# Adding the causal mask on VectorE instead of TensorE, and rounding x on ScalarE instead of VectorE

## The chip, the cores and the metric

The kernel runs on one core of a Trainium2 chip. The metric is the device time of one launch in microseconds (us), and of several runs the median. Four compute engines run their own instruction streams and meet only at semaphores: TensorE (PE in the profile), VectorE (DVE), ScalarE (ACT) and GpSimd (POOL). SyncE (SP) issues most of the DMAs.

## The reference

The input x is 128 sequences of 32 tokens with 256 features. The kernel computes one transformer block with a mixture of experts:

```python
x = x + attn(mix1(x))          # mix1: each sequence times a 32x32 matrix chosen by itok_B_0_7
x = x + moe(mix2(x))           # mix2: the same with itok_B_1_198; 16 experts, top 2
# attn, with every linear layer on a normalised and rounded input:
xn = (x - mean) / sqrt(var + eps)
xq = round(xn * 127 / max|xn|) / (127 / max|xn|)
attn = where(causal, q @ k.T / sqrt(16), -inf)   # 16 heads of 16, sequences of 32
out = softmax(attn) @ v ; out = bitlinear(out, wp)
```

What is computed around the change: the scores of 128 tokens (four sequences of 32) and 16 heads are 128 x 512 numbers, one PSUM bank. A key j of the same sequence that comes after the query gets a very negative number added before the softmax.

## The kernel before, in words

The 4096 tokens are 32 tiles of 128 tokens, four tiles to a group, eight groups. The attention half and the routing are one software pipeline written out by hand: a loop of 12 turns (`for it in range(GROUPS + STAGES)`), in which each engine has its own function `iteration(it)`, a fixed list of steps. Turn `it` works at once on four groups: `it` (mix, statistics, rounding of x, projections to q, k, v), `it-1` (scores, softmax, the product with v), `it-2` (rounding of the attention's output, the projection after it, the residual) and `it-3` (second mix, router, ranks; the scatter of its rows follows one turn later). In the first and last turns some of the steps are absent. Scores exist in turns 1 to 8 and the rounding of x in turns 0 to 7. An engine does its steps in the listed order only, so that a step that waits holds back everything listed after it. After the pipeline comes the expert phase, 79 tiles of rows through the experts, and a final sum.

The path of one tile t of scores, before:

- TensorE, `scores(g, t)`: a product of the identity with `causal_b` puts the mask into the bank (L1172, bf16), and 16 small products add q times k (L1176). It then signals `sc_ready`.
- ScalarE, `copy_scores(g, t)` (L632): copies the bank to `sc` in SBUF and signals `sc_copied`, which also frees the bank for the tile after the next.
- VectorE, `row_max(g, t)` (L863): the maximum of each head's 32 scores.
- GpSimd, `sub_max(g, t)` (L482): subtracts it, in place.
- ScalarE, `exp_` (L643); then TensorE transposes (`transpose_p`, L1189), ScalarE copies (`copy_pT`, L654), TensorE multiplies with v (`attend`, L1204) and VectorE normalises (`norm_o`, L872, L874).

The path of x: statistics (L775, L781 to L784), centring on ScalarE (`centre`, L560), the largest absolute value and its reciprocal on VectorE (`largest_x`, L798 to L802, into `mul`), the step sizes (`step_x`, L811 to L814), and `round_x` (L821): four instructions of VectorE, one a tile, that multiply by `mul` and add MAGIC, which rounds. TensorE then transposes (`transpose_x`, L1096) and ScalarE copies the result (`copy_x`, L587).

VectorE's list in a turn, from the middle of the turn: `largest_x`, `step_x`, `round_x`, `row_max(it-1, 0)`, `rivals` (L900, L902), `route` (L909 to L915), `largest_o` (L828), `row_max(it-1, 1)`, `factor_o` (L834, L836), `scale_k(it, 0)` (L853), `choose`, `place` (to L945), `row_max(it-1, 2)`, `scale_k(it, 1)`, `step_o` (L843, L845), `norm_o(it-1, 0)`, `row_max(it-1, 3)`, `residual(it-2, 0)` (L891), `norm_o(it-1, 1)`. Some steps begin with a drain, which lets the engine finish what it has before the next instruction starts.

GpSimd's list in a turn: scatters (L493, two to a tile) of the group of turn it-4, `rstd_x` (L470), `sub_max(it-1, 0)`, `rstd_o` (L476), two more scatters, `sub_max` 1 to 3.

Of the kernel before, what the change touches and what calls it, by code (L numbers as in the profile page):

```python
# [19 lines left out]
P = 128  # L20
BATCH, SEQ, D = 128, 32, 256
TOKENS = BATCH * SEQ
TILES = TOKENS // P
TG = 4
# [4 lines left out]
H, HD = 16, 16  # L29
# [15 lines left out]
MAGIC = 1.5 * 2.0 ** 23  # L45
QMAX = 127.0
NEG = -1e37
# [5 lines left out]
bf16 = mybir.dt.bfloat16  # L53
i32 = mybir.dt.int32
u32 = mybir.dt.uint32
ALU = mybir.AluOpType
ACT = mybir.ActivationFunctionType
# [8 lines left out]
def build_in(ctx, nc, x, sub, cond, w_mix1, wq, wk, wv, wp, w_mix2, w_router, w_gate, w_up, w_down, out):  # L66
    def sb(name, shape, dt=fp32):
        return ctx.enter_context(nc.sbuf_tensor(name, shape, dt))

    def sem(name):  # L70
        return ctx.enter_context(nc.semaphore(name))
# [30 lines left out]
    ident_b = sb("ident_b", [P, P], bf16)  # L102
# [2 lines left out]
    before = sb("before", [P, P], bf16)  # L105
    warm = sb("warm", [P, 1])
    causal = sb("causal", [P, SEQ])
    causal_b = sb("causal_b", [P, SEQ], bf16)
    seen = sb("seen", [P, BT, SEQ])
    own = sb("own", [P, BT])  # L110
    half = sb("half", [P, 2, TG])
# [3 lines left out]
    cen = sb("cen", [P, 2, TG, D])  # L115
# [5 lines left out]
    amax = sb("amax", [P, 2, TG])  # L121
    mul = sb("mul", [P, 2, TG])
# [13 lines left out]
    sc = [sb(f"sc{i}", [P, H, SEQ]) for i in range(2)]  # L136
# [53 lines left out]
    ps_s = [bank[3], bank[4]]  # L190
# [5 lines left out]
    x_in = [sem("x_in0"), sem("x_in1")]  # L196
    const_ok, bdz_ok, vxz_ok, zero0_ok, zero1_ok = [sem(n) for n in ("const_ok", "bdz_ok", "vxz_ok", "zero0_ok", "zero1_ok")]
    wabs_ok, am_sum, am_ok, wT_ps, wT_ok = [sem(n) for n in ("wabs_ok", "am_sum", "am_ok", "wT_ps", "wT_ok")]
    causal_ok = sem("causal_ok")
    y_ready, var_ok, rstd_ok, centred, s1_ok, z1_ok = [sem(n) for n in ("y_ready", "var_ok", "rstd_ok", "centred", "s1_ok", "z1_ok")]  # L200
    o_var_ok, o_rstd_ok, o_centred, mul_ok, sp_ok, z2_ok = [sem(n) for n in ("o_var_ok", "o_rstd_ok", "o_centred", "mul_ok", "sp_ok", "z2_ok")]
    xqT_ready, xqT_copied, srow_ready, srow_copied = [sem(n) for n in ("xqT_ready", "xqT_copied", "srow_ready", "srow_copied")]
# [2 lines left out]
    sc_ready, sc_copied, mx_ok, sub_ok, exp_ok = [sem(n) for n in ("sc_ready", "sc_copied", "mx_ok", "sub_ok", "exp_ok")]  # L205
# [16 lines left out]
    def wait(eng, s, g, per_group, nth, lag=0):  # L222

        if isinstance(g, int) and g < lag:
            return
        eng.wait_ge(s, (g - lag) * per_group + nth)

    def absent(g):

        return not 0 <= g < GROUPS  # L230
# [43 lines left out]
    with nc.Block() as block:  # L274
# [264 lines left out]
        def _(act):  # L539
            a_ = nc.scalar  # L540
# [80 lines left out]
                    last = a_.activation(v_sb[:, t, :, 0:HD], src[:, k * D:(k + 1) * D].rearrange("p (h r) -> p h r", h=H), ACT.Copy, scale=s_v[:, t:t + 1])  # L621
                last.then_inc(v_copied, 1)

            def copy_scores(g, t):
                if absent(g):
                    return
                wait(act, sc_ready, g, TG, t + 1)
                if t >= 2:
                    wait(act, exp_ok, g, TG, t - 1)
                else:  # L630
                    wait(act, exp_ok, g, TG, TG + t - 1, lag=1)
                a_.activation(sc[t % 2][:, :, :].rearrange("p h j -> p (h j)"), ps_s[t % 2][:, :], ACT.Copy).then_inc(sc_copied, 1)  # L632

            def exp_(g, t):
                if absent(g):
# [10 lines left out]
            def copy_pT(g, t):  # L646
                if absent(g):
                    return
                wait(act, pT_ready, g, TG, t + 1)
                if t >= 2:  # L650
                    wait(act, o_ready, g, TG, t - 1)
                else:
                    wait(act, o_ready, g, TG, TG + t - 1, lag=1)
                a_.activation(pT[t % 2][:, :, :], ps_pt[:, :].rearrange("p (c i) -> p c i", c=SLOTS), ACT.Copy).then_inc(pT_copied, 1)  # L654
# [24 lines left out]
            def iteration(it):  # L679
                copy_pT(it - 2, 2)  # L680
                exp_(it - 2, 3)
                copy_hT(it - 3, 0)
                copy_pT(it - 2, 3)
                copy_hT(it - 3, 1)
                centre(it, 0)
                centre(it, 1)
                if it == 0:
                    copy_w()
                copy_h(it - 3, 0)
                copy_scores(it - 1, 0)  # L690
                centre_o(it - 2)
                copy_scores(it - 1, 1)
                copy_h(it - 3, 1)
                copy_x(it, 0)
                copy_x(it, 1)
                exp_(it - 1, 0)
                copy_srow(it)
                exp_router(it - 3)
                copy_v(it, 0)
                copy_scores(it - 1, 2)  # L700
                copy_pT(it - 1, 0)
                round_o(it - 2)
                exp_(it - 1, 1)
                copy_q(it, 0)
                copy_o(it - 2, 0)
                copy_o(it - 2, 1)
                copy_scores(it - 1, 3)
                copy_pT(it - 1, 1)
                exp_(it - 1, 2)
                copy_q(it, 1)  # L710
                copy_v(it, 1)
# [31 lines left out]
        def _(dve):  # L743
            v = nc.vector
# [20 lines left out]
            dve.drain()  # L765
            v.tensor_reduce(causal[:, :], seen[:, :, :].rearrange("p b j -> p j b"), AX.X, ALU.add)
            dve.drain()
            v.tensor_scalar(causal_b[:, :], causal[:, :], 1.0, -NEG, ALU.subtract, ALU.mult).then_inc(causal_ok, 1)

            def stats1(g, n):  # L770
                if absent(g):
# [14 lines left out]
            def moments_x(g):  # L786
                if not absent(g):
                    moments(g, 0, var_ok)
# [5 lines left out]
            def largest_x(g):  # L794
                if absent(g):
                    return
                wait(dve, centred, g, 2, 2)
                v.tensor_reduce(amax[:, 0, :], cen[:, 0, :, :], AX.X, ALU.max, apply_absolute_value=True)  # L798
                dve.drain()
                v.tensor_scalar(amax[:, 0, :], amax[:, 0, :], AMAX_MIN, 1.0 / QMAX, ALU.max, ALU.mult)  # L800
                dve.drain()
                v.reciprocal(mul[:, 0, :], amax[:, 0, :])  # L802

            def step_x(g):
                if absent(g):
# [6 lines left out]
                dve.drain()  # L812
                v.tensor_scalar(s_qk[g % 2][:, :], s1, c_qk[:, 0:1], HD ** -0.5, ALU.mult, ALU.mult)
                v.tensor_scalar(s_v[:, :], s1, am[:, 2:3], None, ALU.mult).then_inc(s1_ok, 1)  # L814

            def round_x(g):
                if absent(g):
                    return
                dve.drain()
                for t in range(TG):  # L820
                    last = v.tensor_scalar(cen[:, 0, t, :], cen[:, 0, t, :], mul[:, 0, t:t + 1], MAGIC, ALU.mult, ALU.add)  # L821
                last.then_inc(z1_ok, 1)

            def largest_o(g):
                if absent(g):
# [29 lines left out]
            def row_max(g, t):  # L855
                if absent(g):
                    return
                wait(dve, sc_copied, g, TG, t + 1)
                if t >= 2:
                    wait(dve, sub_ok, g, TG, t - 1)  # L860
                else:
                    wait(dve, sub_ok, g, TG, TG + t - 1, lag=1)
                v.tensor_reduce(mx[t % 2][:, :], sc[t % 2][:, :, :], AX.X, ALU.max).then_inc(mx_ok, 1)  # L863

            def norm_o(g, t):
# [81 lines left out]
            def iteration(it):  # L947
                residual(it - 3, 1)
                stats_o(it - 2, 0)
                stats_o(it - 2, 1)  # L950
                stats1(it, 0)
                stats1(it, 1)
                norm_o(it - 2, 2)
                moments_x(it)
                stats_o(it - 2, 2)
                norm_o(it - 2, 3)
                stats_o(it - 2, 3)
                moments_o(it - 2)
                largest_x(it)
                step_x(it)  # L960
                round_x(it)
                row_max(it - 1, 0)
                rivals(it - 3)
                route(it - 3)
                largest_o(it - 2)
                row_max(it - 1, 1)
                factor_o(it - 2)
                scale_k(it, 0)
                choose(it - 3)
                place(it - 3)  # L970
                row_max(it - 1, 2)
                scale_k(it, 1)
                step_o(it - 2)
                norm_o(it - 1, 0)
                row_max(it - 1, 3)
                residual(it - 2, 0)
                norm_o(it - 1, 1)
# [82 lines left out]
        def _(pe):  # L1060
            t_ = nc.tensor
# [98 lines left out]
            def scores(g, t):  # L1160
                if absent(g):
                    return
                if t == 0:
                    wait(pe, kx_in, g, 16 * HC, 16 * HC)
                    wait(pe, q_copied, g, 2, 2)
                    if g == 0:
                        pe.wait_ge(causal_ok, 1)
                if t >= 2:
                    wait(pe, sc_copied, g, TG, t - 1)
                else:  # L1170
                    wait(pe, sc_copied, g, TG, TG + t - 1, lag=1)
                t_.matmul(ps_s[t % 2][:, :], ident_b[:, :], causal_b[:, :].unsqueeze(1).to_broadcast([P, H, SEQ]), start=True, stop=False, skip_group_check=True)  # L1172
                for c in range(KC):
                    for b in range(BT):
                        cols = slice(t * P + b * SEQ, t * P + (b + 1) * SEQ)
                        last = t_.matmul(ps_s[t % 2][b * SEQ:(b + 1) * SEQ, c * HC * SEQ:(c + 1) * HC * SEQ], qT[g % 2][:, c, cols], kx[g % 2][:, c, :, cols],  # L1176
                                         start=False, stop=True, skip_group_check=True)
                last.then_inc(sc_ready, 1)

            def transpose_p(g, t):  # L1180
# [196 lines left out]
```

## Time and profile before

| | |
|---|---|
| median of 3 runs | 438.31 us (435.69 to 440.52) |
| the profiled execution | 435.76 us, its span in the trace 434.0 us |
| the pipeline of 12 turns | from the start to about 262 us of the span |
| the expert phase and the final sum | from about 266 us to the end |
| mean granted clock of TensorE | 0.899 |
| share of the span busy | PE 75%, DVE 62%, ACT 57%, POOL 49% |

A turn is seen best between the starts of L775, which VectorE runs once a turn. In turns 4 to 7 these lie 24.71 to 25.08 us apart. Busy time is an average of stages with different limits; the pipeline and the expert phase are different regimes, and what concerns the scores lies in the pipeline alone. The times in the rows are microseconds from the start of the span. Where several instructions of one line stand together (x4), the length is from the start of the first to the end of the last.

### The profile page before, as it was taken

How to read it: one execution, taken by the hardware profiler on the slowest of the kernel's cores; microseconds unless marked ns; L12 is line 12 of the kernel's file. 1: busy time of each engine (PE TensorE's matmuls, PEld its weight loads, DVE VectorE, ACT ScalarE, POOL GpSimd, SP SyncE). 2: the span in 40 equal slices, each digit the busy share in tenths (PEclk: the TensorE clock that was granted, in tenths of full speed). 3: DMA queues.
4: the chain of work that ended last, by engine and by line, in shares of the span. 5: the costliest groups of instructions: out<-in, count | busy, mean ns of one | idle time of the engine just before them, and what ended most of it. 6: DMA issues, size and time to landing. Idle time of an engine off the chain costs nothing.

```text
span 434.0 us, 10950 instructions
## 1 busy us (share of the span) xinstructions
PE 324.7 (75%) x3257; PEld 251.5 (58%) x3257; DVE 267.7 (62%) x929; ACT 248.7 (57%) x580; POOL 214.0 (49%) x232
## 2 busy tenths in 40 slices
PE   0444989999999999999985702999799979993000
PEld 0332556768666676767564601989688868992000
DVE  2544487899988989898787381344244433441775
ACT  9144568787886978778766310566466645662000
POOL 3643223126645464654758662366556664764000
PEclk9969899999999999999997755899999998998555
DMA  7614545535636371644656857466546654631999
GB/s 230 173 52 85 125 107 123 120 87 134 160 77 179 92 195 52 151 107 88 180 137 178 240 193 253 111 178 183 153 128 181 173 160 121 181 101 37 369 400 354
DMA packets 76896, 68.87 MB, mean 159 GB/s; under 512 B 41002, under 2 KB 65967, under 8 KB 76720
## 3 DMA queue, kind: packets, MB, share of 16 engines
q1 hardware_dynamic: 65200, 44.03, 41.0%
q0 software_dynamic: 7296, 20.02, 12.4%
q10 hardware_dynamic: 4352, 4.20, 2.8%
q8 instruction: 28, 0.46, 0.5%
q14 instruction: 20, 0.16, 0.1%
HBM read 35.36 MB, written 30.62 MB: 152 GB/s over the span
## 4 chain that ended last, share of the span: by engine, by line
PE 39%; DVE 19%; issue 13%; DMA 7%; POOL 6%; DVEq 6%; SPq 6%; ACT 3%; POOLq 1%; ACTq 0%
PE bank L1338 9%; PE bank L1349 6%; SPq L413 4%; POOL y_d L533 4%; DMA arena<-y_d 3%; PE bank L1331 3%; PE bank L1176 2%; DVE stats L881 2%; SPq L344 2%; PE bank L1125 2%; PE bank L1110 2%; DVE amax L834 2%; PE bank L1240 2%; PE bank L1253 2%; POOL routed L493 2%
## 5 line engine op out<-in xcount | busy, mean ns | idle before, releaser
L533 POOL DMA_INDIRECT y_d<-cen,di x79 | 77.8, 985 | 56.3 <-issue 31.7
L1040 DVE SCALAR_TENSOR_TENSOR kT<-kT,hrow,bank 128x96 f32<-128x96 f32 x79 | 24.8, 314 | 80.7 <-ACT kT L728 79.9
L493 POOL DMA_INDIRECT routed<-hrow,posi x64 | 62.8, 982 | 21.1 <-issue 16.8
L482 POOL TENSOR_TENSOR sc<-sc,mx 128x512 f32<-128x512 f32 x32 | 33.6, 1052 | 73.1 <-DVE mx L863 72.9
L1338 PE MATMUL bank<-arena,qT 128*128 x316 | 67.8, 339 | 0.1
L1338 PEld LDWEIGHTS bank<-arena,qT 128*128 128x128 f32 x316 | 52.2, 199 | 0.6 <-issue 0.5
L1331 PE MATMUL bank<-ident,hrow 128*128 128x128 f32 x158 | 31.9, 286 | 25.2 <-DMA hrow<-routed 19.2
L1349 PE MATMUL bank<-arena,sc 96*128 x158 | 48.3, 389 | 0.0
L723 ACT ACTIVATE qT<-bank 128x256 f32<-128x256 f32 x79 | 29.9, 379 | 26.1 <-PE bank L1331 26.0
L733 ACT ACTIVATE cen<-bank 128x256 f32<-128x256 f32 x79 | 30.4, 384 | 25.3 <-PE bank L1349 24.2
L1331 PEld LDWEIGHTS bank<-ident,hrow 128*128 128x128 f32 x158 | 23.0, 149 | 34.3 <-DMA hrow<-routed 19.5
L1176 PE MATMUL bank<-arena,qT 128*32 128x256 f32 x512 | 35.1, 393 | 0.0
L728 ACT ACTIVATE kT<-bank 128x96 f32<-128x96 f32 x79 | 19.9, 251 | 19.7 <-PE bank L1338 18.1
L654 ACT ACTIVATE pT<-bank 128x512 f32<-128x512 f32 x32 | 19.6, 611 | 12.1 <-PE bank L1189 11.8
L1349 PEld LDWEIGHTS bank<-arena,sc 96*128 96x128 f32 x158 | 24.3, 194 | 3.6 <-issue 0.4
L632 ACT ACTIVATE sc<-bank 128x512 f32<-128x512 f32 x32 | 19.5, 608 | 11.4 <-PE bank L1176 11.4
L863 DVE TENSOR_REDUCE mx<-sc 128x16 f32<-128x512 f32 x32 | 21.7, 680 | 4.4 <-ACT sc L632 4.4
L1204 PE MATMUL bank<-vx,pT 128*32 128x68 f32 x1024 | 21.8, 224 | 2.3 <-DVE cen L874 1.2
L643 ACT ACTIVATE pr<-sc,s_qk 128x512 f32<-128x512 f32 x32 | 23.3, 727 | 0.0
L1204 PEld LDWEIGHTS bank<-vx,pT 128*32 128x32 f32 x1024 | 16.8, 108 | 10.9 <-issue 6.4
L1176 PEld LDWEIGHTS bank<-arena,qT 128*32 128x32 f32 x512 | 13.5, 110 | 15.9 <-issue 10.6
L1344 PE MATMUL bank<-ident,kT 128*96 128x128 f32 x79 | 22.0, 279 | 0.2 <-DVE di L1042 0.2
(169 smaller groups left out, 730.2 us busy)
## 6 DMA issues: line engine op xcount, KB each, us to landing
hrow<-routed SPq DMA_DIRECT2D x79, 129.0 KB, 2.3
arena<-y_d SPq DMA_DIRECT2D x16, 512.0 KB, 12.4
v_d<-v_sb SPq DMA_DIRECT2D x8, 544.0 KB
vx<-v_d SPq DMA_DIRECT2D x32, 136.0 KB
X<-in_x SPq DMA_DIRECT2D x8, 512.0 KB, 3.5
arena<-kT SPq DMA_DIRECT2D x64, 64.0 KB
out_x<-X ACTq DMA_DIRECT2D x16, 256.0 KB, 8.4
arena<-in_L_ffn_gate_w SPq DMA_DIRECT2D x4, 384.0 KB, 3.6
```

What stands on the lines that cost most here:

```text
L482: g_.tensor_tensor(sc[t % 2][:, :, :], sc[t % 2][:, :, :], mx[t % 2][:, :].unsqueeze(2).to_broadcast([P, H, SEQ]), ALU.subtract).then_inc( ...
L493: g_.indirect_dma_start(routed, bass.IndirectOffsetOnAxis(ap=posi[g % 2][:, t, k:k + 1], axis=0), hrow[:, g % 2, t, k, :], None).then_inc( ...
L533: g_.indirect_dma_start(y_d, bass.IndirectOffsetOnAxis(ap=di[:, n:n + 1], axis=0), ye[n], None, bounds_check=Y_ROWS - 1, oob_is_err=False) ...
L643: a_.activation(pr[t % 2][:, :, :, :].rearrange("p c s j -> p s c j"), sc[t % 2][:, :, :].rearrange("p (s c) j -> p s c j", c=SLOTS), ACT. ...
L723: a_.activation(xeT[j % 2], bank[j % 2][:, 0:D].rearrange("p (c t) -> p c t", c=KC), ACT.Copy).then_inc(xeT_copied, 1)
L733: a_.activation(ye[n], bank[6 + n % 2][:, 0:D], ACT.Copy).then_inc(ye_copied, 1)
L1040: v.scalar_tensor_tensor(out=hh[n % 2], in0=sg[n % 2], scalar=xe[n][:, D + 1:D + 2], in1=bank[2 + n % 2][:, F:2 * F], op0=ALU.mult, op1=AL ...
L1176: last = t_.matmul(ps_s[t % 2][b * SEQ:(b + 1) * SEQ, c * HC * SEQ:(c + 1) * HC * SEQ], qT[g % 2][:, c, cols], kx[g % 2][:, c, :, cols], s ...
L1204: last = t_.matmul(o[b * SEQ:(b + 1) * SEQ, :, c, :], pT[t % 2][:, c, b * SEQ:(b + 1) * SEQ], vx[:, t * BT + b, :, c * VW:(c + 1) * VW], s ...
L1331: last = t_.transpose(bank[j % 2][:, c * P:(c + 1) * P], xe[j][:, c * P:(c + 1) * P], ident[:, :])
L1338: last = t_.matmul(bank[2 + n][:, 0:2 * F], xeT[n][:, c, :], gu[:, c, bass.ds(expert[m + LAG - 1], 1), :].rearrange("p o f -> p (o f)"), s ...
L1349: t_.matmul(bank[6 + n][:, 0:D], hhT[n], dw[:, bass.ds(expert[m], 1), :].rearrange("p o d -> p (o d)"), start=True, stop=True).then_inc(ye ...
```

## The change

The mask no longer goes through TensorE. `causal` stays in fp32 and VectorE adds it while it brings the scores from PSUM to SBUF, inside `row_max`; ScalarE's `copy_scores` is gone. `round_x` moves from VectorE to ScalarE, between `centre_o` and `copy_h(it-3, 1)`, with a semaphore `mul_x_ok` that VectorE gives after the reciprocal. The waits that `copy_scores` had (`sc_ready`, and `exp_ok` of the tile before last) are now VectorE's, ahead of the addition.

```diff
-            def copy_scores(g, t):
-                ...
-                a_.activation(sc[t % 2][:, :, :].rearrange("p h j -> p (h j)"), ps_s[t % 2][:, :], ACT.Copy).then_inc(sc_copied, 1)
+            def round_x(g):
+                ...
+                wait(act, mul_x_ok, g, 1, 1)
+                for t in range(TG):
+                    last = a_.activation(cen[:, 0, t, :], cen[:, 0, t, :], ACT.Copy, bias=MAGIC, scale=mul[:, 0, t:t + 1])
+                last.then_inc(z1_ok, 1)
@@ ScalarE's list @@
                 copy_h(it - 3, 0)
-                copy_scores(it - 1, 0)
                 centre_o(it - 2)
-                copy_scores(it - 1, 1)
+                round_x(it)
                 copy_h(it - 3, 1)
...
@@ VectorE @@
-            v.tensor_scalar(causal_b[:, :], causal[:, :], 1.0, -NEG, ALU.subtract, ALU.mult).then_inc(causal_ok, 1)
+            v.tensor_scalar(causal[:, :], causal[:, :], 1.0, -NEG, ALU.subtract, ALU.mult)
...
-                v.reciprocal(mul[:, 0, :], amax[:, 0, :])
+                v.reciprocal(mul[:, 0, :], amax[:, 0, :]).then_inc(mul_x_ok, 1)
...
-            def round_x(g):
-                ...
-                dve.drain()
-                for t in range(TG):
-                    last = v.tensor_scalar(cen[:, 0, t, :], cen[:, 0, t, :], mul[:, 0, t:t + 1], MAGIC, ALU.mult, ALU.add)
-                last.then_inc(z1_ok, 1)
...
             def row_max(g, t):
-                wait(dve, sc_copied, g, TG, t + 1)
+                wait(dve, sc_ready, g, TG, t + 1)
                 if t >= 2:
-                    wait(dve, sub_ok, g, TG, t - 1)
+                    wait(dve, exp_ok, g, TG, t - 1)
                 else:
-                    wait(dve, sub_ok, g, TG, TG + t - 1, lag=1)
+                    wait(dve, exp_ok, g, TG, TG + t - 1, lag=1)
+                v.tensor_tensor(sc[t % 2][:, :, :], ps_s[t % 2][:, :].rearrange("p (h j) -> p h j", h=H),
+                                causal[:, :].unsqueeze(1).to_broadcast([P, H, SEQ]), ALU.add).then_inc(sc_copied, 1)
+                dve.drain()
                 v.tensor_reduce(mx[t % 2][:, :], sc[t % 2][:, :, :], AX.X, ALU.max).then_inc(mx_ok, 1)
@@ TensorE @@
-                t_.matmul(ps_s[t % 2][:, :], ident_b[:, :], causal_b[:, :].unsqueeze(1).to_broadcast([P, H, SEQ]), start=True, stop=False, skip_group_check=True)
                 for c in range(KC):
                     for b in range(BT):
                         ...
-                                         start=False, stop=True, skip_group_check=True)
+                                         start=True, stop=True)
```

The other three `copy_scores` calls of ScalarE's list and the `round_x(it)` call of VectorE's list go too.

## Rows read from the trace of the kernel before

**Rows 1.** Busy time by engine: turn 6, and sum of turns 4 to 7

```profile
core 0: us, PE busy (x) PEld busy (x) DVE busy (x) ACT busy (x) POOL busy (x), PEclk, DMA share, GB/s
...
154.88:179.61 24.73, 24.05 (x328) 17.24 (x323) 22.30 (x79) 19.84 (x42) 14.11 (x14) 1.00 0.46 114
...
sum 99.30, PE 95.91 PEld 68.72 DVE 89.13 ACT 79.42 POOL 56.56; mean PE 23.98 PEld 17.18 DVE 22.28 ACT 19.86 POOL 14.14
```

**Rows 2.** What VectorE waited for, 85 to 203 us: total, times, longest

```profile
DVE amax L800 <- issue: 0.4, 1, 0.4
```

**Rows 3.** VectorE in time order, turn 6 (start, length, engine, line)

```profile
162.21 0.22 DVE L814 TENSOR_SCALAR s_v<-step_of,am 128x4 f32<-128x4 f32 x1
...
162.53 1.14 DVE L821 TENSOR_SCALAR cen<-cen,mul 128x256 f32<-128x256 f32 x4
...
163.58 0.68 DVE L863 TENSOR_REDUCE mx<-sc 128x16 f32<-128x512 f32 x1
...
166.62 1.21 DVE L828 TENSOR_REDUCE amax<-cen 128x4 f32<-128x1024 f32 x1
...
167.75 0.68 DVE L863 TENSOR_REDUCE mx<-sc 128x16 f32<-128x512 f32 x1
...
168.52 1.50 DVE L834 TENSOR_SCALAR amax<-amax 128x4 f32<-128x4 f32 x1
...
173.28 0.68 DVE L853 TENSOR_TENSOR kT<-bank,s_row 128x512 f32<-128x512 f32 x1
...
174.06 0.46 DVE L843 TENSOR_TENSOR step_of<-amax,rstd 128x4 f32<-128x4 f32 x1
```

**Rows 4.** GpSimd in order of time, turn 6

```profile
167.94 0.96 POOL L493 DMA_INDIRECT routed<-hrow,posi  x1 [0.30 <-issue]
...
168.91 1.07 POOL L482 TENSOR_TENSOR sc<-sc,mx 128x512 f32<-128x512 f32 x1
...
173.44 1.05 POOL L482 TENSOR_TENSOR sc<-sc,mx 128x512 f32<-128x512 f32 x1 [3.46 <-DVE mx L863]
```

**Rows 5.** VectorE in order of time, L834 in turns 2 and 3

```profile
69.73 0.17 DVE L834 TENSOR_SCALAR amax<-amax 128x4 f32<-128x4 f32 x1
...
94.39 1.06 DVE L834 TENSOR_SCALAR amax<-amax 128x4 f32<-128x4 f32 x1
```

**Rows 6.** GpSimd in order of time, its subtraction in turn 3

```profile
94.37 1.05 POOL L482 TENSOR_TENSOR sc<-sc,mx 128x512 f32<-128x512 f32 x1 [2.14 <-DVE mx L863]
```

**Rows 7.** TensorE in order of time, turn 6

```profile
164.05 0.38 PE L1172 MATMUL bank<-causal_b,ident_b 128*128 128x512 bf16 x1
...
164.36 1.07 PE L1176 MATMUL bank<-arena,qT 128*32 128x256 f32 x16
...
165.37 1.09 PE L1096 MATMUL bank<-ident,cen 128*128 128x128 f32 x8
...
171.06 0.59 PE L1125 MATMUL bank<-xq,wT 128*128 128x512 bf16 x2 [0.43 <-DVE kT L853]
```

**Rows 8.** ScalarE in order of time, turn 6

```profile
160.63 1.74 ACT L569 ACTIVATE cen<-cen,nmean 128x256 f32<-128x256 f32 x4
...
170.31 1.70 ACT L578 ACTIVATE cen<-cen,mul 128x256 f32<-128x256 f32 x4 [0.27 <-DVE mul L836]
```

**Rows 9.** TensorE in order of time, turns 1 and 2

```profile
43.33 0.61 PE L1172 MATMUL bank<-causal_b,ident_b 128*128 128x512 bf16 x1 [4.62 <-DMA arena<-kT]
...
67.38 1.09 PE L1096 MATMUL bank<-ident,cen 128*128 128x128 f32 x8 [0.81 <-DVE cen L821]
```

**Rows 10.** VectorE in order of time, turn 8

```profile
209.47 0.69 DVE L863 TENSOR_REDUCE mx<-sc 128x16 f32<-128x512 f32 x1 [1.35 <-ACT sc L632]
...
214.47 1.47 DVE L834 TENSOR_SCALAR amax<-amax 128x4 f32<-128x4 f32 x1
```

**Rows 11.** TensorE in order of time, start of turn 9

```profile
222.78 1.13 PE L1240 MATMUL bank<-bd,X 128*128 128x128 f32 x8 [0.29 <-DVE X L891]
```

**Rows 12.** Busy time in one stretch, columns as in rows 1

```profile
215.00:240.00 25.00, 18.19 (x250) 14.26 (x249) 20.25 (x69) 15.70 (x32) 17.31 (x15) 0.88 0.60 163
```

More of the change, by code:

```diff
@@ L107, in build_in @@
     causal = sb("causal", [P, SEQ])
-    causal_b = sb("causal_b", [P, SEQ], bf16)
     seen = sb("seen", [P, BT, SEQ])
@@ L198, in build_in @@
     wabs_ok, am_sum, am_ok, wT_ps, wT_ok = [sem(n) for n in ("wabs_ok", "am_sum", "am_ok", "wT_ps", "wT_ok")]
-    causal_ok = sem("causal_ok")
+    mul_x_ok = sem("mul_x_ok")
     y_ready, var_ok, rstd_ok, centred, s1_ok, z1_ok = [sem(n) for n in ("y_ready", "var_ok", "rstd_ok", "centred", "s1_ok", "z1_ok")]
@@ L622, in copy_v @@
                 last.then_inc(v_copied, 1)
-            def copy_scores(g, t):
+            def round_x(g):
                 if absent(g):
                     return
[L627 to L631, printed above, removed]
-                a_.activation(sc[t % 2][:, :, :].rearrange("p h j -> p (h j)"), ps_s[t % 2][:, :], ACT.Copy).then_inc(sc_copied, 1)
+                wait(act, mul_x_ok, g, 1, 1)
+                for t in range(TG):
+                    last = a_.activation(cen[:, 0, t, :], cen[:, 0, t, :], ACT.Copy, bias=MAGIC, scale=mul[:, 0, t:t + 1])
+                last.then_inc(z1_ok, 1)
             def exp_(g, t):
@@ L699, in iteration @@
                 copy_v(it, 0)
-                copy_scores(it - 1, 2)
                 copy_pT(it - 1, 0)
@@ L706, in iteration @@
                 copy_o(it - 2, 1)
-                copy_scores(it - 1, 3)
                 copy_pT(it - 1, 1)
@@ L814, in step_x @@
                 v.tensor_scalar(s_v[:, :], s1, am[:, 2:3], None, ALU.mult).then_inc(s1_ok, 1)
-            def round_x(g):
-                if absent(g):
-                    return
-                dve.drain()
-                for t in range(TG):
-                    last = v.tensor_scalar(cen[:, 0, t, :], cen[:, 0, t, :], mul[:, 0, t:t + 1], MAGIC, ALU.mult, ALU.add)
-                last.then_inc(z1_ok, 1)
             def largest_o(g):
@@ L960, in iteration @@
                 step_x(it)
-                round_x(it)
                 row_max(it - 1, 0)
@@ L1165, in scores @@
                     wait(pe, q_copied, g, 2, 2)
-                    if g == 0:
-                        pe.wait_ge(causal_ok, 1)
                 if t >= 2:
```

## The prediction

> **What bounds the kernel now.** I first read the table of busy time by slices to find the regime: scores exist only in the pipeline, so everything up to about 225 us of the span can move, and the expert phase after it is only shifted. Then I read whole turns. A turn of the steady part takes 24.73 us, with TensorE busy for 24.05 of it (97%), VectorE for 22.30 (90%), ScalarE for 19.84 and GpSimd for 14.11 [rows 1]. That looks like TensorE. But the list of waits of VectorE between 85 and 203 us, nearly five turns, has a single entry of 0.4 us [rows 2]: the rest of its "idle" tenth is drains of 0.07 to 0.09 us between dependent instructions. So VectorE is full. TensorE is nearly full as well, but it is TensorE that waits for VectorE once in a turn, 0.43 us for the scaled k [rows 7], and never the other way. The chain of waits says the same: in a turn it stays on VectorE but for one excursion through TensorE beside which VectorE is working too. What VectorE's list grows by, each steady turn grows by; what TensorE's list loses makes room and nothing more.
>
> **What VectorE gains and loses.** (1) The new addition has the form of `scale_k`, one operand in PSUM, one in SBUF, 128x512 fp32, result to SBUF: 0.68 us [rows 3]. (2) Before, an instruction that depends on nothing just ahead starts some 0.08 us before its predecessor ends: L863 at 167.75 against the end of L828 at 167.83. After a drain the next starts 0.09 us after the end (L863 ends at 168.43, L834 starts at 168.52) [rows 3]. The addition takes the early start, and the reduction begins after 0.68 and about 0.09 us of drain: each `row_max` costs 0.77 us more, four a turn 3.08. The new instruction with its broadcast mask stands nowhere in the trace; its bounds are 0.60 us (what `scale_k` costs net of the overlap) and 0.80 with some bubble, so 2.8 to 3.6 a turn. (3) `round_x` leaves: from 162.35, where the next instruction could start behind L814, to the start of L863 at 163.58 [rows 3], 1.23 us less. (4) L834, four numbers a partition, took 1.50 us [rows 3]. It ends at 170.02, with GpSimd's subtraction at 169.98 [rows 4]; the same instruction took 0.17 in turn 2, and 1.06 in turn 3, where the subtraction started at 94.37 beside it [rows 5, 6]. It is held while GpSimd subtracts. The subtraction of tile 1 began late at 168.91 because two scatters ran until 168.90 [rows 4]. With the change these come 0.46 us earlier (1.23 less 0.77), and the maximum of tile 1 0.31 later (2 x 0.77 less 1.23), 168.74; the scatters end at 168.44, so the subtraction starts at about 168.8 and L834 lasts until 169.9. Two additions on, VectorE stands where it stood: it has lost nothing by then. (5) Tiles 2 and 3 follow with 0.77 each and nothing to hide them; L843 stays held for the same 0.3 us behind the subtraction of tile 2, at the same distance. So a steady turn grows by about 1.5 us. The new addition itself is not held by GpSimd: L853 at 173.28 ran in 0.68 us with the subtraction starting at 173.44 beside it, and L843 after it was held [rows 3, 4].
>
> **TensorE** loses four mask products, 0.31 us each from start to start (164.05 to 164.36) [rows 7], 1.24 a turn, which only lets it wait longer for VectorE. Its bank is now freed by VectorE: `scores(it-1, 2)`, at 164.05, needs the addition of tile 0, which ends at about 163.0, and `scores(it-1, 3)` needs that of tile 1, at 168.0 against 168.7 before; neither sets the end. **ScalarE** loses four copies and gets four roundings, as long as L578's, 1.70 us [rows 8]. `centre_o` ended at 162.37 and can start 0.3 earlier with no copy ahead of it, and `mul` is there before L814 starts at 162.21 [rows 3], so the rounding runs from about 162.1 to 163.8, against an end of 163.67 on VectorE; TensorE comes to the transposes at 165.37 [rows 7], about 164.4 without three masks. Cover 0.6 us; were it gone, the projections of k would come later, and `scale_k(it, 0)` is late next. No DMA is added; SP's spreads of k hang on `scale_k(it, 1)`, late by 0.8, and GpSimd's scatters keep their place between VectorE's steps.
>
> **Ends of the pipeline.** Turn 0: ScalarE's rounding is 0.5 us longer but starts earlier, nothing. Turns 1 and 2 are led by TensorE, which waited for the spread k and ran its first masks at 1.2 GHz for 0.61 us each, and in turn 2 waited 0.81 us for the rounded x [rows 9]. Two slow and two fast masks are 1.7 us of turn 1, the most that can come back; VectorE has slack there, but its additions eat part of the latency, and in turn 2 TensorE's third scores now wait for VectorE's first addition. I take a gain of 1.0, from 0 to 1.7, by the start of turn 3. Turn 3 has no scatters, so that no hold shrinks: 3.08 less 1.23, +1.9. Turns 4 to 6: 3 x 1.5 = 4.5. Turn 7 gives 1.5 again; in turn 8 there is no rounding to take away, VectorE waited 1.35 us for the first scores [rows 10], and its first addition goes there, the second mostly into the hold of L834 (1.47 before, scatters ahead of it again), the last two stand: about +1.2, and turn 9 hangs on them, as TensorE there waits for the residual [rows 11]. Sum: -1.0 + 1.9 + 4.5 + 1.5 + 1.2 = **+8.1 us**. On the profiled execution that is 435.76 + 8.1 = 443.9 us. The median of the three runs lies 2.55 above that execution, within the spread of runs, so I put the median after at **446.4 us**, 1.8% slower.
>
> **Rivals.** *Order at the lock (same).* GpSimd won in turn 3 by 0.02 us [rows 5, 6], and in the new turn L834 and the subtraction start equally close. If VectorE came first, L834 would take 0.17 instead of 1.06, 0.9 a turn in turns 3 to 7, and the sum is 3.6: 441.9 us. For it: the case is a race. Against: in turn 3, in the same position, GpSimd won. The Trainium skill says of this lock that whoever issues first holds it for the whole instruction (SBUF — State Buffer, Who interferes with whom); by that rule alone either order could come, and the trace's turn 3 is the measured one. *TensorE's clock (slower still).* The clock granted was 1.00 in these turns and 0.88 between 215 and 240 us, where TensorE was busy for 18.19 of 25 us [rows 12]. The new turn has it at about 22.8 of 26.2. At 0.9 that work is 25.3 us, still under the turn, but its leg from k to the residual stretches by a tenth of some 5 us: +0.5 to 1 a turn, 450 to 452 us. The Trainium skill asks for matmuls back to back since the engine scales by utilisation (Perfetto Trace Analysis, Matmul Optimizations); by that rule this case would come. Against it: after the short waits of turn 8 TensorE still did eight products at 222.78 in 1.13 us [rows 11], as in the full turns. *TensorE is the bound (faster).* Its 97% are real and VectorE's drains give way under pressure: each turn 1 to 8 loses 1.24 us, 438.31 - 9.9 = 428.4 us. It decides if VectorE has over 1.8 us of slack a turn. Against: the one wait of 0.4 us in five turns. *The first turns give more and the additions overlap*: 0.60 each and 1.7 back, 3.6 less 1.5: within 1% as well, 441 to 442.5 us.
>
> **Chances.** Forecast 0.60; lock 0.13; clock 0.12; cheap additions 0.07; TensorE bound 0.08. A measurement of this kernel tells about 1% (4.4 us) from no change. Slower by over 1%: forecast and clock, 0.72. Within: lock and cheap additions, 0.20. Faster 0.08. The range runs from below the lock's 441.9, less 3.9 us (the spread of the three runs around their median is -2.6 to +2.2, and a cheaper addition may come along), to the clock's 452: 438 to 452. It leaves out the faster case and the tails.
>
> **What would show it.** After the change the turns of the steady part, from L775 to L775, are 26.2 us; VectorE still has no waits there; the addition takes 0.68 us and the reduction starts 0.09 after it; L834 lasts 1.1 in turns 3 to 7; TensorE waits 2 us or more a turn for VectorE at a clock of 1.00; turn 3 starts 1 us earlier. The expert phase is as long as before. It is wrong if turns are shorter than 25 us, if VectorE waits for ScalarE's products, or if `round_x` on ScalarE holds the transposes of x.

## The result, and the profile after

The changed kernel takes 446.38 us (median of 10 runs, 445.08 to 447.19) against 439.87 us before (10 runs, 435.69 to 441.33): ratio 1.0156, 95% interval 1.0127 to 1.0185. A second comparison, in the last experiment below, gave 1.0188 (1.0146 to 1.0230). The medians lie 6.5 us apart here and 6.9 there, and the second ratio by itself stands for 8.3: it is slower by 6.5 to 8 us. Each ratio is estimated from all the runs of its comparison but those in a slower state of the chip, so that it can differ from the quotient of the two medians.

First the steady turns. The busy time by engine from one L769 to the next (the L775 of before), columns as in [rows 1], is for turn 6:

```profile
core 0: us, PE busy (x) PEld busy (x) DVE busy (x) ACT busy (x) POOL busy (x), PEclk, DMA share, GB/s
158.66:185.17 26.51, 23.51 (x325) 16.91 (x314) 23.45 (x79) 19.66 (x42) 14.06 (x14) 1.00 0.42 102
```

Against [rows 1] the turn is 1.78 us longer, VectorE is busy for 1.15 more, TensorE for 0.54 less (its records overlap, so they show less than the 1.24 from start to start). Who waits for whom is in TensorE's list of waits for the same turn (total, times, longest):

```profile
PE bank L1113 <- DVE kT L839: 1.3, 1, 1.3
PE bank L1145 <- DVE kT L839: 0.7, 1, 0.7
PE bank L1189 <- DVE cen L863: 0.5, 1, 0.5
PE bank L1225 <- DVE X L880: 0.2, 1, 0.2
PE bank L1161 <- DVE sc L849: 0.2, 1, 0.2
```

TensorE now waits five times, 2.9 us in all, and each time for VectorE; before it waited twice, 0.43 for k [rows 7] and 0.20 for the normalised o, which the prediction left out. VectorE's own list for the turn holds one entry, 0.4 us that the profile calls issue. VectorE in order of time shows the added work and where it goes (start, length):

```profile
166.33 0.22 DVE L808 TENSOR_SCALAR s_v<-step_of,am 128x4 f32<-128x4 f32 x1
166.46 0.68 DVE L849 TENSOR_TENSOR sc<-bank,causal 128x512 f32<-128x512 f32 x1
167.24 0.69 DVE L852 TENSOR_REDUCE mx<-sc 128x16 f32<-128x512 f32 x1
...
171.41 0.68 DVE L849 TENSOR_TENSOR sc<-bank,causal 128x512 f32<-128x512 f32 x1
172.19 0.69 DVE L852 TENSOR_REDUCE mx<-sc 128x16 f32<-128x512 f32 x1
172.97 1.06 DVE L820 TENSOR_SCALAR amax<-amax 128x4 f32<-128x4 f32 x1
```

The addition takes 0.68 us and the reduction starts 0.10 after its end: 0.78 us for each of the four. L820 is the L834 of before: held for 1.06 instead of 1.50 [rows 3], as GpSimd's subtraction now starts beside it:

```profile
171.60 0.96 POOL L492 DMA_INDIRECT routed<-hrow,posi  x1 [0.30 <-issue]
172.96 1.04 POOL L481 TENSOR_TENSOR sc<-sc,mx 128x512 f32<-128x512 f32 x1 [0.41 <-DVE mx L852]
```

Where the turns start (the statistics of x, on VectorE; for turn 9 TensorE's first product after the residual) in the first profiled execution of each kernel:

| start of turn | 1 | 2 | 3 | 4 | 5 | 6 | 7 | 9 (TensorE) |
|---|---|---|---|---|---|---|---|---|
| before, us | 37.89 | 58.53 | 80.40 | 105.02 | 129.81 | 154.88 | 179.61 | 222.78 |
| after, us | 38.36 | 57.53 | 79.43 | 105.66 | 132.22 | 158.66 | 185.17 | 231.30 |
| difference | +0.5 | -1.0 | -1.0 | +0.6 | +2.4 | +3.8 | +5.6 | +8.5 |

So far the sum of the prediction holds, at 8.5 us for its 8.1. But the two profiled executions end 11.3 us apart (447.02 against 435.76 us), and turn 9, where the sum had nothing, adds 4.7. First, TensorE ran the products from 231.30 us on at a granted clock of 0.51, and VectorE's step that waits for the router comes 10.04 us later than before, so 1.5 are lost up to there:

```profile
229.56 0.42 DVE L900 MAX8 top<-bank 128x8 f32<-128x16 f32 x4 [0.54 <-PE bank L1253]
```
```profile
239.60 0.42 DVE L889 MAX8 top<-bank 128x8 f32<-128x16 f32 x4 [0.73 <-PE bank L1238]
```

Second, GpSimd in this turn zeroes the pad rows, in one memset of 3.56 us. In the profile after, GpSimd and VectorE in order of time show:

```profile
242.49 3.56 POOL L498 MEMSET arena<- 128x4128 f32 x1
```
```profile
242.76 3.32 DVE L820 TENSOR_SCALAR amax<-amax 128x4 f32<-128x4 f32 x1
```

The memset holds L820 from 242.76 to 246.08. L822 gives ScalarE the factor for rounding o, and TensorE waits 5.93 us for it. In the first profile of before the same L834 was done at 232.89, the memset came at 233.84 and held only the last instruction of `place`, L945:

```profile
233.84 3.55 POOL L499 MEMSET arena<- 128x4128 f32 x1
```
```profile
234.78 2.65 DVE L945 CAST posi<-posf 128x8 int32<-128x8 f32 x1
```

That was hidden beside the chain through ScalarE and TensorE, so the hold of L820 is 3.15 us more. After turn 9 some 1.9 us come back, in the expert phase above all (below). A profile can catch a kernel in a lucky execution, and that of before was one: 4.1 us under the median of its ten runs.

### The profile page after: what moved, and what is told of

It reads as the page before. It is cut to its first block, busy times and chain, and to the rows that moved or that the text cites. A ratio compares the mean times of both kernels' runs of the same rounds, so it can differ in the third digit from the quotient of the medians.

```text
span 445.3 us, 10880 instructions
## 1 busy us (share of the span) xinstructions
PE 316.8 (71%) x3225; PEld 248.3 (56%) x3225; DVE 280.1 (63%) x929; ACT 246.8 (55%) x580; POOL 213.3 (48%) x232
## 4 chain that ended last, share of the span: by engine, by line
PE 27%; DVE 26%; issue 13%; DVEq 11%; DMA 7%; POOL 6%; SPq 6%; ACT 3%; POOLq 1%; ACTq 0%
PE bank L1323 9%; PE bank L1334 5%; DVEq L851 4%; SPq L412 4%; POOL y_d L532 3%; DMA arena<-y_d 3%; DVE mx L852 3%; PE bank L1316 3%; DVE amax L820 2%; DVE stats L870 2%; SPq L343 2%; DVE cen L863 2%; DVE stats L769 2%; DVE amax L814 2%; POOL routed L492 2%
## 5 line engine op out<-in xcount | busy, mean ns | idle before, releaser
L1323 PE MATMUL bank<-arena,qT 128*128 x316 | 66.6, 334 | 0.0
L1323 PEld LDWEIGHTS bank<-arena,qT 128*128 128x128 f32 x316 | 51.2, 196 | 0.3 <-issue 0.2
L727 ACT ACTIVATE cen<-bank 128x256 f32<-128x256 f32 x79 | 30.3, 383 | 25.1 <-PE bank L1334 24.1
L1334 PEld LDWEIGHTS bank<-arena,sc 96*128 96x128 f32 x158 | 24.1, 192 | 3.6 <-issue 0.5
L1161 PEld LDWEIGHTS bank<-arena,qT 128*32 128x32 f32 x512 | 14.4, 113 | 20.9 <-DMA arena<-kT 6.7
L1113 PE MATMUL bank<-xq,wT 128*128 128x512 bf16 x64 | 18.7, 381 | 7.1 <-DVE kT L839 6.2
L849 DVE TENSOR_TENSOR sc<-bank,causal 128x512 f32<-128x512 f32 x32 | 21.9, 684 | 0.6 <-PE bank L1161 0.4
```

What stands on the lines that cost most here:

```text
L727: a_.activation(ye[n], bank[6 + n % 2][:, 0:D], ACT.Copy).then_inc(ye_copied, 1)
L1323: last = t_.matmul(bank[2 + n][:, 0:2 * F], xeT[n][:, c, :], gu[:, c, bass.ds(expert[m + LAG - 1], 1), :].rearrange("p o f -> p (o f)"), s ...
L1334: t_.matmul(bank[6 + n][:, 0:D], hhT[n], dw[:, bass.ds(expert[m], 1), :].rearrange("p o d -> p (o d)"), start=True, stop=True).then_inc(ye ...
```

## The experiments

The theory: VectorE's list of instructions sets the steady turn; TensorE and ScalarE have slack that the change only moves. The rival: TensorE, at 97% busy, sets it. Beside them stands the question of turn 9.

**The kernel before, profiled again.** No edit.

> The kernel before, unchanged, profiled a second time. Its profiled execution took 435.76 us, 4.1 below the median of ten runs, while the changed kernel's profiled execution took 447.02, 0.6 above its median, so the two traces stand 11.3 us apart where the medians stand 6.5. Theory (race at the pad): in turn 9 GpSimd's memset of the pad rows either finds L834 already done, as in the trace of before, or holds it for about 3.3 us, as in the trace after; a run of before that takes about 440 us shows L834 at about 3.3 us in turn 9 and the turns up to 8 as before (24.7 to 25.1 us). Rival (spread of the expert phase): L834 stays at 0.17 in turn 9 and the time from the first expert product to the last scatter of its rows differs by 2 us or more from the 127.8 of the first trace.

It took 438.22 us. Neither theory got the place right: L834 in turn 9 took 0.17 us, but the memset was there all the same and held another instruction, L926 in `choose`, ahead of the sums that free the bank for TensorE's second four transposes. In the first profile L926 had taken 0.17 us. VectorE, GpSimd and TensorE in order of time:

```profile
233.75 4.30 DVE L926 TENSOR_SCALAR hrow<-hrow 128x8 f32<-128x8 f32 x1
```
```profile
234.47 3.55 POOL L499 MEMSET arena<- 128x4128 f32 x1
```
```profile
239.07 1.09 PE L1110 MATMUL bank<-ident,cen 128*128 128x128 f32 x4 [2.38 <-DVE filled L940]
```

The steady turns repeat to 0.02 us (24.63, 24.77, 25.07, 24.71 for turns 3 to 6), so the trace's turns can be compared one by one, while what follows turn 8 cannot from one execution. Nor can turns 1 and 2: here turn 3 starts at 81.31 us, not at 80.40. The expert phase, from the first transposes to the last scatter of its rows, also varies. First row before, second the kernel after (columns as above):

```profile
268.80:396.60 127.80, 119.27 (x711) 105.43 (x711) 50.08 (x237) 73.12 (x237) 76.82 (x78) 0.95 0.53 147
```
```profile
281.60:407.60 126.00, 117.47 (x711) 103.59 (x711) 50.14 (x237) 73.05 (x237) 76.78 (x79) 0.97 0.54 149
```

TensorE is busy 1.8 us longer at a granted clock of 0.95 than at 0.97, which is the 1.8 us of the stretch; the second profile of before gave 126.1 us, at 0.97. The difference is one between executions and not one between the kernels.

**The mask alone.** VectorE adds the mask, the rounding stays on VectorE:

```diff
@@ against the kernel after @@
-                round_x(it)            # ScalarE
 ...
                 step_x(it)
+                round_x(it)            # VectorE, as before
```

> VectorE adds the mask, but the rounding of x stays on VectorE. Theory (VectorE's list sets the turn): four additions of 0.77 us, none of it paid back but 0.3 to 0.4 at the hold of L834: steady turns of 24.7 + 2.7 = 27.4 us, the whole 15 us over the kernel before, about 454 to 457. Rival (TensorE sets the turn): the four mask products are gone, 1.24 us a turn less, 23.5 us.

454.60 us, 1.0365 (1.0273 to 1.0457) of before. Turn 6:

```profile
164.85:192.27 27.42, 23.59 (x326) 16.93 (x315) 24.61 (x82) 18.04 (x38) 14.08 (x15) 1.00 0.39 96
```

27.42 us against 24.73: 2.7 more, four times 0.78 less the 0.44 by which the hold of L834 shrinks (1.06 here too). The rival, which wanted 23.5, is out.

**The rounding alone.** Mask and copies as before, the rounding on ScalarE after `centre_o`:

```diff
@@ against the kernel before @@
                 copy_scores(it - 1, 0)
                 centre_o(it - 2)
+                round_x(it)
                 copy_scores(it - 1, 1)
 ...
                 step_x(it)
-                round_x(it)
```

> The mask stays a product of TensorE and the scores are copied by ScalarE as before; the rounding of x moves to ScalarE. Theory: VectorE's list gets 1.23 us shorter; TensorE with 24.05 us busy and its waits of about 0.6 for VectorE is next, so steady turns fall to 24.1 to 24.4 us and the whole by 2 to 4 us, 436 to 438. Rival (ScalarE, 19.84 + 1.6 busy, holds its queue up with the longer list, and copies and transposes come later): steady turns of 25 us or more, no gain.

433.79 us, 0.9895 (0.9857 to 0.9933): this half of the change is the good one. Turns 3 to 6 take 23.83 or 23.84 us each:

```profile
128.15:151.99 23.84, 23.76 (x318) 17.32 (x316) 21.21 (x74) 20.98 (x47) 14.08 (x14) 1.00 0.60 148
```

The turn fell below the 24.1 to 24.4 that was expected, and the median below the 436 to 438: TensorE is busy for 23.76 of 23.84 us and its list of waits from 85 to 200 us is empty. With 1.23 us off VectorE's list the bound has passed to TensorE, 0.9 us lower. ScalarE, at 20.98, does not hold TensorE up.

**No mask at all.** TensorE's product left out of the kernel before, nothing in its place:

```diff
-                t_.matmul(ps_s[t % 2][:, :], ident_b[:, :], causal_b[:, :].unsqueeze(1).to_broadcast([P, H, SEQ]), start=True, stop=False, skip_group_check=True)
 ...
-                                         start=False, stop=True, skip_group_check=True)
+                                         start=True, stop=True)
```

> The kernel before without the mask product, and with no mask at all (every key of the sequence is attended to, so the routing of the tokens differs too; only the pipeline's turns are to be compared). Theory: TensorE's relief of 1.24 us a turn only lets it wait longer, steady turns stay at 24.5 to 24.8 us, the first two turns lose 1 to 1.7 us, the whole 1 to 3 us. Rival (TensorE sets the turn): turns of 23.5 us, the whole 8 to 10 us shorter.

434.90 us, 0.9962 (0.9915 to 1.0009). Turns 3 to 6 take 24.64, 24.79, 25.07 and 24.73 us, those of the kernel before to 0.02 us. Turn 6, and TensorE's first wait in it:

```profile
154.19:178.92 24.73, 23.17 (x323) 17.01 (x319) 22.29 (x79) 19.84 (x42) 14.11 (x15) 1.00 0.44 111
```
```profile
PE bank L1125 <- DVE kT L853: 1.3, 1, 1.3
```

The wait for k grew from 0.43 to 1.3 us and the turn did not move. Taking 1.24 us off an engine that is busy for 97% of the time was worth nothing in the steady turn.

**TensorE keeps its product in the changed kernel**, with zeros in place of the mask:

```diff
@@ against the kernel after @@
+                t_.matmul(ps_s[t % 2][:, :], ident_b[:, :], zeros_b[:, :].unsqueeze(1).to_broadcast([P, H, SEQ]), start=True, stop=False, skip_group_check=True)
 ...
-                                         start=True, stop=True)
+                                         start=False, stop=True, skip_group_check=True)
```

> The changed kernel, in which TensorE still does the product into the bank first, but with zeros in place of the mask; VectorE adds the mask. Theory (VectorE's list sets the turn): steady turns of 26.4 to 26.6 us as in the changed kernel, since TensorE waits over 2 us a turn; only turns 1 and 2 get 1 to 1.7 us longer. TensorE's clock at the start of turn 9, where the changed kernel ran its first products at 1.2 GHz, stays at 2.4 GHz if the missing products were the reason. Rival (TensorE sets the turn): 1.24 us a turn more, 10 us in all.

448.02 us, 1.0225 (1.0157 to 1.0294) of before. Turns 3 to 6: 26.24, 26.58, 26.47, 26.53 us, against 26.23, 26.56, 26.44, 26.51. TensorE's relief in the changed kernel is worth 0.02 us a steady turn; turns 1 and 2 were 1.8 us longer together (20.39 and 22.44 against 19.17 and 21.90), about what was expected of the products; but the same two turns vary by 1.4 us between two executions of one kernel (42.5 and 43.9 us together in the two profiles of before), so this one pair does not show it. TensorE's clock at the start of turn 9 stayed at its higher level, eight products in 1.13 us. That does not make the missing products the reason for the low clock: the changed kernel with ScalarE's zeroing, below, has no such products either and ran these eight in 1.13 us too.

**The pad rows zeroed by ScalarE**, after its copies of o in turn 9; once in the changed kernel, once in the kernel before, once with the rounding alone:

```diff
@@ GpSimd @@
-                if it == GROUPS + 1:
-                    zero_pad()         # g_.memset(pad[:, :, :], 0.0).then_inc(pad_ok, 1)
@@ ScalarE @@
                 copy_o(it - 2, 1)
+                if it == GROUPS + 1:
+                    zero_pad()         # act.wait_ge(sc_ready, TILES); a_.memzero(pad[:, :, :]).then_inc(pad_ok, 1)
```

> The changed kernel, with the zeroing of the pad rows (GpSimd's memset, 3.56 us in turn 9) done by ScalarE after copy_o of turn 9, where it idled for some 4 us. Theory: GpSimd's memset held VectorE (L820 for 3.32 us instead of 0.17) and with it the rounding of o, the projection and the last residual; without it turn 9 is 3 us shorter, the median 443 to 443.7 instead of 446.4. Rival (the hold was hidden, or ScalarE's zeroing holds its copies up instead): within 1 us of 446.4.

444.12 us, 1.0145 (1.0066 to 1.0224) of before. L819, the same instruction, at 241.71 takes 0.17:

```profile
241.71 0.17 DVE L819 TENSOR_SCALAR amax<-amax 128x4 f32<-128x4 f32 x1
```

> The kernel before with the zeroing of the pad rows done by ScalarE after copy_o of turn 9. Theory: in the second profile of before L926 was held for 4.30 us by the memset and TensorE's second transposes of o waited for it; in the first profile only L945 was held (2.65 us), which cost nothing. So the median falls by about 3 us, to 435, and both this and the changed kernel lose the same, their distance staying at 7 to 8.5 us. Rival (a chance of the profile): no change, 438.

435.74 us, 0.9923 (0.9887 to 0.9958). ScalarE's zeroing ran where it had idled, and its next copy waited for TensorE, not for ScalarE:

```profile
238.13 3.64 ACT L668 ACTIVATE arena<-arena 128x4128 uint32<-128x4128 uint32 x1
242.54 0.60 ACT L664 ACTIVATE hT<-bank 128x512 f32<-128x512 f32 x1 [0.77 <-PE bank L1239]
```

The gain was 2.3 to 2.9 us in the changed kernel, against its two medians from other comparisons, and 2.75 in the kernel before, a little under the 3 expected. The medians of the pair stand 8.4 us apart, near the 8.5 of the turns; but that of the changed kernel is from four runs between 442.79 and 447.81 us, so the agreement may be chance.

> Rounding of x on ScalarE, the mask still TensorE's product, the copies ScalarE's, and the pad rows zeroed by ScalarE. If both effects are their own the gains add: 438 - 4 - 3 = 431 us. Rival: ScalarE, which has the rounding now, is late for turn 10's copies: 434.

431.58 us, 0.9857 (0.9803 to 0.9911), 6.9 us under the kernel before in the same rounds and 15 under the changed one: the two gains add, and this version beats both kernels. Its steady turns are 23.84 to 23.86 us.

**The changed kernel again.**

> The changed kernel once more, beside the kernel before in the same rounds. The first comparison gave 1.0156 (1.0127 to 1.0185), 6.5 us; the pair without GpSimd's memset stood 8.4 us apart (444.12 and 435.74). If the sum of the turns (+8.5 us up to the start of turn 9) is the whole, and the memset costs both the same, the ratio is 1.018 to 1.020. If the memset costs the kernel before more than the changed one, the ratio stays at 1.015 to 1.016. In the profile the steady turns are 26.2 to 26.6 us; where the memset's hold falls on L820 the turn-9 transposes of o start at least 3 us after the rounding could have, where it falls on the instruction of line 915 the second four wait, and TensorE's first products of turn 9 show whether the low clock there was a chance of the one execution (e5_after_pad_act ran them at 1.13 us for eight).

446.99 us against 440.14, 1.0188 (1.0146 to 1.0230); steady turns 26.24, 26.58, 26.45, 26.53. Again the memset held L820 for 3.32 us, and again TensorE's first eight products of turn 9 ran at the low clock, 2.05 us. In the profile after they are:

```profile
231.30 2.01 PE L1225 MATMUL bank<-bd,X 128*128 128x128 f32 x8 [1.07 <-DVE X L880]
233.24 1.14 PE L1189 MATMUL bank<-vx,pT 128*32 128x68 f32 x32
```

and in the kernel with ScalarE's zeroing, after the same wait of 1.07 us:

```profile
231.77 1.13 PE L1224 MATMUL bank<-bd,X 128*128 128x128 f32 x8 [1.07 <-DVE X L879]
```

The intervals of the two comparisons, 1.0127 to 1.0185 and 1.0146 to 1.0230, overlap and do not settle whether the memset costs the changed kernel more, less or the same as it costs the kernel before.

## Why the prediction was right, and where it was not

**The bound** was read rightly: VectorE full, TensorE nearly so but waiting. The mask-only and the no-mask kernels show it from both sides, and the kernel with the zero product a third time. The Trainium skill warns of one of these numbers: the share of time in which matmuls run is no good measure of how close TensorE is to its roofline, while for VectorE occupancy is a fair one (Perfetto Trace Analysis, Identifying the Most-Contended Engine). Here 97% was not the bound, as the turn stayed at 24.73 us with 1.24 us of products gone. It was not far from it either: with 1.23 us off VectorE's list TensorE, busy for 23.76 us, set the turn at 23.84, so its room was 0.9 us.

**The addition**: 0.77 us predicted, 0.78 measured (0.68 and a drain of 0.10). The form of `scale_k` was the right row to take it from.

**The rounding**: 1.23 us taken off VectorE. The changed kernel's turn 3 is 1.18 us shorter than that of the mask-only kernel, turns 4 to 6 only 0.88 to 0.99. The rest is "issue" waits in VectorE's stream, of 0.15, 0.45, 0.16 and 0.42 us in turns 3 to 6, the same to 0.02 us in the second profile of the changed kernel. The kernel before had one of 0.45 in turn 3, ahead of the window of [rows 2], and one of 0.43 in turn 5; the mask-only kernel none in these four. This is the term that was mis-sized: 1.5 us a turn predicted for turns 4 to 6, 1.77, 1.37 and 1.78 measured, 4.9 in all against 4.5. Without the issue waits of either kernel they would be 1.32, 1.64 and 1.36. What these waits are is open.

**The hold of L834**: 1.06 us as predicted, in every turn from 3 to 8, and in turn 2 as well, where it had been 0.17. GpSimd won the race each time, so the rival at the lock, with 441.9 us, did not come. The Trainium skill names `tensor_scalar` and casts as VectorE instructions that can take the ports shared with GpSimd, a `tensor_tensor` with both inputs in SBUF as one that contends with GpSimd's reads, and reductions as free of both, and says that the second to issue is blocked for the whole instruction of the first (SBUF — State Buffer, Who interferes with whom). What was held in these traces fits as to its kind: L834, L926 and L945 are of the first; L843 [rows 3] and, in turn 6 of the changed kernel, the 128x4 subtraction L891 (0.75 us for 0.17) are of the second, beside GpSimd's subtraction; no reduction was held. Who comes first is less clear, as the last section says.

**TensorE and ScalarE**: the fourth scores waited 0.2 us for the addition of tile 1, the rounding on ScalarE held nothing. TensorE's clock stayed at 1.00 in the steady turns, so that rival fell there.

**The ends**: -0.97 us at the start of turn 3 for the -1.0 predicted. The sign is shown, the match is luck: with the code up to turn 8 unchanged, turn 3 starts at 80.40, 81.31 and 81.29 us in three executions of the kernel before and of its variant with ScalarE's zeroing, and at 79.43, 78.66 and 79.77 in the three of the changed kernel, so that a pair can show anything from -0.6 to -2.7. Turn 3 added 1.61 instead of 1.9: the kernel before had an issue wait of 0.45 us there, the changed one of 0.15. Turns 7 and 8 added 2.96 against 2.7. At the start of turn 9 the sum was 8.1 and the trace 8.5.

**What failed** is the step from the start of turn 9 to the end, taken as merely shifted, and with it "the profiled execution plus the sum". The list of held instructions should have included GpSimd's memset of 3.55 us: the trace of before showed L945 at 2.65 us beside it. Which instruction it hits is decided by small shifts between VectorE and GpSimd, and three outcomes were seen: L945 at no cost, L926 with TensorE's second transposes late by 2.4, L834 with the rounding of o late by 3.15. Between the first two lie some hundredths of a us (the memset starts 1.12 and 1.10 us after L834), to the third it is 1.4 us (it starts 0.27 ahead of L820). The other term put at nothing is TensorE's clock at the start of turn 9, 1.5 us; the rival on the clock looked for it in the steady turns. And the offset between the profiled execution and the median was 2.55 us by three runs, 4.1 by ten. The predicted 446.4 us equals the measured 446.4 partly by luck: the median of before was 1.6 us higher than the one used, and the difference 1.6 us smaller than the sum, in that first comparison. In the second comparison and in the pair without the memset the differences are 6.9 and 8.4 us.

## What to carry to other kernels

Before work is moved off the busiest-looking engine, read who waits for whom in one steady turn: an engine at 97% that waits for one at 90% is not the bound, and an engine whose idle tenth is all drains is full. Price each half of a change by itself; here one half was worth -0.9 us a turn and the other +2.7, and the version to keep is the first with the pad rows zeroed by ScalarE. Where small VectorE instructions run beside GpSimd, look for a long GpSimd instruction off the path: its cost is decided by which of them it meets, and an engine that idles there, as ScalarE did in turn 9, can take it.

## What the runs showed of the hardware

- A VectorE instruction of 0.17 us lasted up to 4.32 us (L926, in the mask-only and the no-mask kernel) while GpSimd only wrote to SBUF (the memset, 3.56 us). `tensor_scalar` and a cast were held by it; in the first profile of before the reduction L943 took its 0.28 us inside the memset. The hold can begin before GpSimd's instruction shows: L834 was held from 0.4 us ahead of the subtraction, while a scatter of GpSimd still ran [rows 3, 4], and L926 was held when it started 0.71 to 0.73 us ahead of the memset, in four executions (the second of before, mask only, no mask, zero product), and not at 0.74, in the first profile of before. Why is open.
- The clock granted to TensorE fell to its lower level for the first products of turn 9 in both profiled executions of the changed kernel (2.01 and 2.05 us for eight products, against 1.13, at granted clocks of 0.51 and 0.50), after waits of 1.15 and 1.07 us with 1.3 us of products between them, and not in its two variants, with ScalarE's zeroing and with the zero product, which had the same waits. What decides it is open. Both executions with the low clock are those in which the memset met L834: VectorE's last two tiles of o came later by what TensorE lost, some 1.5 us, and in the zero-product kernel, at the higher clock, the memset starts 1.10 us after L834. That the clock caused it was not tried by itself.
